# Reordering a fused graph-network kernel at its phase boundaries: the ysum copy first, statistics in two blocks, cosine groups moved

### What is the reference?

```python
h = relu(layernorm(x))
s = einsum('bid,bij->bjd', h, adj) / adj.sum(-1)[:, :, None]
x = x + relu(concat([h, s]) @ W.T + b)                # layer L0
h = relu(layernorm(x))
for i in range(3):                                    # layer L1
    h = h @ W_i + b_i
    nh = h / max(norm(h), 1e-12)
    cos = nh @ nh.T                                   # 1024 x 1024
    h = einsum('bpq,bqc->bpc', adj * cos, h)          # relu after it, but for i == 2
return x + h
```

### What does the change do?

Four things change. ScalarE's list in a slot now begins with the copy of ysum, ahead of mov_hi of two slots later. The layer-norm statistics of the entry (E_bn) are split into two blocks of four tiles, the first up to two ticks earlier than the second; those of the second layer norm are split in the same slot. In the last slot of a phase the six cosine matmuls of three slots ahead all stand ahead of the last low sums, where three stood ahead of them and three behind. In the first slot of a phase the six cosine matmuls stand ahead of the first high sums, where they stood behind them.

```diff
--- before.py
+++ after.py
@@ -57,6 +57,8 @@
 
     def later(self, s, ticks):
         want = self.tick(s) + ticks
+        while self.tick(s) > want:
+            s -= 1
         while self.tick(s) < want:
             s += 1
         return s
@@ -71,7 +73,8 @@
         s = free
         while self.tick(s) > self.tick(free) - 4:
             s -= 1
-        self.put("E_bn", g, s)
+        self.put("E_bn", g, self.later(s, -2))
+        self.put("E_bn2", g, s)
         self.put("E_root", g, self.later(s, 2))
         self.put("E_nrm", g, self.later(s, 3))
         self.put("E_h", g, self.later(s, 4))
@@ -346,13 +349,12 @@
 
         @block.tensor
         def _(pe):
-            def cosines(s, portion=slice(0, 6)):
-
+            def cosines(s):
                 q, (f, g) = s % NT, phase(s)
                 c = cos_item(s)
                 i = plan.cos_index[f, g] % 2
                 hi, lo = ht_hi[i], ht_lo[i]
-                if c >= 2 and portion.start == 0:
+                if c >= 2:
                     pe.wait_ge(ew_done, 2 * c - 2)
                 cols = slice(q * P, (q + 1) * P)
                 products = [(lo, hi), (hi, lo), (hi, hi)]
@@ -360,14 +362,13 @@
                     order = [(p, h) for h in range(2) for p in products]
                 else:
                     order = [(p, h) for p in products for h in range(2)]
-                for (sta, mov), h in order[portion]:
+                for (sta, mov), h in order:
                     if q == 0 and (sta, mov) == products[0]:
                         pe.wait_ge(stage_read[h], stage_nth["tr", (f, g)] + 1)
                     part = slice(h * HALF, (h + 1) * HALF)
                     mm = nc.tensor.matmul(gram[:, c % 2, part], sta[:, cols], mov[:, part],
                                           start=(sta is lo), stop=(sta is hi and mov is hi))
-                if portion.stop == 6:
-                    mm.then_inc(cos_done, 1)
+                mm.then_inc(cos_done, 1)
 
             def sum_high(s):
                 q, p = s % NT, s // NT
@@ -418,21 +419,19 @@
 
             pe.wait_ge(const_in, 16)
             for s in range(plan.first, plan.end):
+                ahead = 0 <= s + COS_AHEAD < SLOTS and is_cos(s + COS_AHEAD)
+                first = ahead and s > 0 and s % NT == 0
+                if first:
+
+                    cosines(s + COS_AHEAD)
                 if 0 <= s < SLOTS:
                     sum_high(s)
                     if s % NT > 0:
                         sum_low(s - 1)
-                ahead = 0 <= s + COS_AHEAD < SLOTS and is_cos(s + COS_AHEAD)
+                if ahead and not first:
+                    cosines(s + COS_AHEAD)
                 if 0 <= s < SLOTS and s % NT == NT - 1:
-
-
-                    if ahead:
-                        cosines(s + COS_AHEAD, slice(0, 3))
                     sum_low(s)
-                    if ahead:
-                        cosines(s + COS_AHEAD, slice(3, 6))
-                elif ahead:
-                    cosines(s + COS_AHEAD)
                 for g in plan.due("O_out", s):
                     product("O_out", g, lambda t, cols: yt[:, cols], (y_read, plan.pos[3, g] + 1))
                 for f, g in plan.due("H", s):
@@ -481,19 +480,21 @@
                 nc.vector.tensor_tensor(mov_lo[:, s % RING_LO, :], adj_tile(s),
                                         mov_hi[:, s % RING_HI, :].bitcast(F32), ALU.subtract).then_inc(lo_dve, 1)
 
-            def statistics(i, n, src, ready, at_least):
-
-                for h, ts, _ in HALVES:
-                    dve.wait_ge(ready[h], at_least)
-                    for t in range(NT)[ts]:
-                        b = nc.vector.bn_stats(bn6[i][:, t, :], src[:, t, :])
+            def statistics(i, n, h, src, ready, at_least):
+
+                ts = HALVES[h][1]
+                dve.wait_ge(ready[h], at_least)
+                for t in range(NT)[ts]:
+                    b = nc.vector.bn_stats(bn6[i][:, t, :], src[:, t, :])
                 b.then_inc(bn_done[i], 1)
-                dve.wait_ge(bn_done[i], n + 1)
-                for t in range(NT):
+                dve.wait_ge(bn_done[i], 2 * n + h + 1)
+                for t in range(NT)[ts]:
                     m = nc.vector.bn_aggr(mean[i][:, t, 0:2], bn6[i][:, t, :])
                 m.then_inc(mean_done[i], 1)
-                dve.wait_ge(mean_done[i], n + 1)
-                nc.vector.tensor_reduce(var[i][:, :], mean[i][:, :, 1:3], AX, ALU.add).then_inc(var_done[i], 1)
+                if h == 1:
+                    dve.wait_ge(mean_done[i], 2 * n + 2)
+                    nc.vector.tensor_reduce(var[i][:, :], mean[i][:, :, 1:3], AX, ALU.add)\
+                        .then_inc(var_done[i], 1)
 
             def inverse_root(i, n, to):
 
@@ -555,7 +556,8 @@
                             out=x1_sb[g % 4][:, ts, :], in0=stage[:, ts, :], scalar=0.0,
                             in1=x_sb[g % 2][:, ts, :], op0=ALU.max, op1=ALU.add).then_inc(stage_read[h], 1)
                 for g in plan.due("B_bn", s):
-                    statistics(1, plan.nth("B_bn", g), x1_sb[g % 4], stage_read, stage_nth["B_z", g] + 1)
+                    for h in range(2):
+                        statistics(1, plan.nth("B_bn", g), h, x1_sb[g % 4], stage_read, stage_nth["B_z", g] + 1)
                 for g in plan.due("B_nrm", s):
                     if plan.nth("B_nrm", g) > 0:
                         dve.wait_ge(second_h[1], plan.nth("B_nrm", g))
@@ -604,9 +606,9 @@
                         nc.vector.tensor_tensor(tiles(sta_lo[p % 2][:, cols]), src[:, ts, :],
                                                 tiles(sta_hi[p % 2][:, cols]).bitcast(F32), ALU.subtract)\
                             .then_inc(sta_lo_done[h], 1)
-                for g in plan.due("E_bn", s):
-                    n = plan.nth("E_bn", g)
-                    statistics(0, n, x_sb[g % 2], [x_in[g % 2]] * 2, 16 * (g // 2 + 1))
+                for h, step in enumerate(["E_bn", "E_bn2"]):
+                    for g in plan.due(step, s):
+                        statistics(0, plan.nth(step, g), h, x_sb[g % 2], [x_in[g % 2]] * 2, 16 * (g // 2 + 1))
                 for g in plan.due("E_nrm", s):
                     n = plan.nth("E_nrm", g)
                     if n > 0:
@@ -679,9 +681,6 @@
                 return stage_nth[{0: ("B_z", g), 1: ("H", (2, g)), 2: ("H", (3, g)), 3: ("O_out", g)}[f]]
 
             for s in range(plan.first, plan.end):
-                if 0 <= s + HI_AHEAD < SLOTS:
-                    high_part(s + HI_AHEAD)
-
                 for f, g in plan.due("y", s):
                     p = plan.pos[f, g]
                     if p > 0:
@@ -693,6 +692,9 @@
                             act.wait_ge(item_done, NT * (p + 1))
                         nc.scalar.activation(yt[:, cols], ysum[:, cols], ACT.Relu if f in (1, 2) else ACT.Copy)\
                             .then_inc(y_read[h], 1)
+                if 0 <= s + HI_AHEAD < SLOTS:
+                    high_part(s + HI_AHEAD)
+
                 for g in plan.due("B_root", s):
                     half_root(1, plan.nth("B_bn", g))
                 for g in plan.due("B_h", s):
```

### What does the profiler show before the change?

The page is one execution under the profiler, slowest core; times in us unless marked ns, Lnnn a source line. Parts: engine busy times, 40 slices in busy tenths (PEclk is TensorE's granted clock), DMA queues, the critical chain, the costliest instruction groups (busy, mean ns, idle before and its releaser), DMA issues.

```text
span 838.8 us, 11770 instructions
## 1 busy us (share of the span) xinstructions
PE 765.8 (91%) x3712; PEld 622.2 (74%) x3712; DVE 629.3 (75%) x1348; ACT 515.1 (61%) x1273; POOL 503.1 (60%) x388
## 2 busy tenths in 40 slices
PE   4958789899999999989899999989989999999997
PEld 3756578677777788867687788768777778888775
DVE  5858567869989677677888866778888867767774
ACT  6744655666694666657767555566668466565562
POOL 0006368751626888773363678876163678888886
PEclk9979999999999999999999999999999999999999
DMA  8982000004442260001543442000444220000001
GB/s 331 363 315 76 1 0 1 1 1 159 172 147 101 101 225 1 2 1 52 202 148 121 156 141 86 2 1 1 151 152 175 101 101 25 2 1 1 1 0 51
DMA packets 34254, 76.91 MB, mean 92 GB/s; under 512 B 1296, under 2 KB 17680, under 8 KB 34192
## 3 DMA queue, kind: packets, MB, share of 16 engines
q1 hardware_dynamic: 34192, 76.16, 25.5%
HBM read 71.96 MB, written 4.19 MB: 91 GB/s over the span
## 4 chain that ended last, share of the span: by engine, by line
PE 52%; DVE 26%; ACT 11%; issue 8%; POOL 2%; DMA 1%; ACTq 0%; DVEq 0%; POOLq 0%
PE gram L367 20%; PE ysum L389 17%; DVE ew L472 7%; PE ysum L398 7%; PE stage L414 6%; DVE sta_lo L604 4%; PE stage L416 3%; ACT mov_hi L640 3%; ACT val L658 3%; DVE mov_lo L481 3%; DVE bn L489 3%; ACT squares L724 2%; POOL mov_lo L762 2%; ACT yt L694 1%; DVE pair L503 1%
## 5 line engine op out<-in xcount | busy, mean ns | idle before, releaser
L762 POOL TENSOR_TENSOR mov_lo<-ew,mov_hi 128x512 fp32r<-128x512 f32 x384 | 502.9, 1335 | 327.9 <-ACT mov_hi L640 267.3
L640 ACT ACTIVATE mov_hi<-ew 128x512 fp32r<-128x512 f32 x384 | 228.9, 629 | 263.2 <-DVE ew L472 205.2
L472 DVE SCALAR_TENSOR_TENSOR ew<-gram,rnorm,adjt_sb 128x512 f32<-128x512 f32 x384 | 267.5, 742 | 91.5 <-PE gram L367 79.5
L389 PE MATMUL ysum<-mov_hi,sta_hi 128*128 128x512 f32 x512 | 176.0, 414 | 29.1 <-ACT yt L694 22.0
L389 PE MATMUL ysum<-mov_hi,sta_lo 128*128 128x512 f32 x512 | 165.4, 394 | 0.0
L398 PE MATMUL ysum<-mov_lo,sta_hi 128*128 128x512 f32 x512 | 158.2, 391 | 2.1 <-POOL mov_lo L762 1.4
L389 PEld LDWEIGHTS ysum<-mov_hi,sta_hi 128*128 128x128 f32 x512 | 91.2, 190 | 58.5 <-issue 38.7
L367 PE MATMUL gram<-ht_hi,ht_lo 128*128 128x512 f32 x384 | 127.2, 403 | 4.1 <-DVE ew L472 3.8
L367 PE MATMUL gram<-ht_lo,ht_hi 128*128 128x512 f32 x384 | 128.9, 397 | 0.0
L367 PE MATMUL gram<-ht_hi 128*128 128x512 f32 x384 | 124.7, 396 | 0.0
L398 PEld LDWEIGHTS ysum<-mov_lo,sta_hi 128*128 128x128 f32 x512 | 95.7, 188 | 26.1 <-POOL mov_lo L762 3.1
(11 more groups left out here) (43 smaller groups left out, 621.5 us busy)
## 6 DMA issues: line engine op xcount, KB each, us to landing
adj_sb<-in_adj SPq DMA_DIRECT2D x32, 1024.0 KB, 5.0
adjt_sb<-in_adj_t SPq DMA_DIRECT2D x32, 1024.0 KB, 4.8
x_sb<-in_x SPq DMA_DIRECT2D x8, 512.0 KB, 6.6
out<-x_sb SPq DMA_DIRECT2D x8, 512.0 KB, 3.2
cst<-in_consts SPq DMA_DIRECT2D x1, 640.0 KB, 5.0
```

Source lines behind the costliest of these rows:

```text
L389: mm = nc.tensor.matmul(ysum[:, part], sta[:, q * P:(q + 1) * P], mov_hi[:, s % RING_HI, part], start=(q == 0 and sta is hi), stop=False)
L472: nc.vector.scalar_tensor_tensor(out=ew[:, c % RING_EW, cols], in0=gram[:, c % 2, cols], scalar=rnorm[plan.cos_index[f, g] % 4][:, q:q + 1 ...
L640: nc.scalar.activation(mov_hi[:, s % RING_HI, cols], ew[:, c % RING_EW, cols], ACT.Copy)\
L762: nc.gpsimd.tensor_tensor(mov_lo[:, s % RING_LO, cols], ew[:, c % RING_EW, cols], mov_hi[:, s % RING_HI, cols].bitcast(F32), ALU.subtract)\
```

### What were the times without the change?

| what | value |
|---|---|
| median of 3 executions | 841.12 us (837.56 to 841.33) |
| the profiled execution: its own time, its span | 840.54 us, 838.8 us |
| mean granted TensorE clock, share of full | 0.976 |
| TensorE matmuls, busy | 765.8 us (91%), 3712 matmuls |
| VectorE, busy | 629.3 us (75%) |
| ScalarE, busy | 515.1 us (61%) |
| GpSimd, busy | 503.1 us (60%) |
| chain that ended last, by engine | TensorE 52%, VectorE 26%, ScalarE 11% |

### What happened to the run time?

Faster: a run takes 0.61% less time than it did.

The changed kernel took 836.09 us (median; 834.73 to 838.26) against 841.45 us for the kernel before (837.56 to 843.53): ratio 0.9939, 95% interval 0.9924 to 0.9955. That is 5.4 us faster, 0.6%, where 12 us were forecast; it lies inside the stated range of 819 to 839 us, and less than half of the forecast gain came.

What follows compares the result with a forecast made beforehand. The prediction took the kernel's middle as bound by TensorE, busy about 95 of every 100 us, the rest gaps. Its terms: 841 - 16 (copy wait) - 3 (statistics split) + 7 (mov_hi delay) = 829 us, range 819 to 839.

Steps and rivals of the forecast that it cites:

- the wait of the first highs for the copy (22.0 us): At phase starts, first high sums wait for ScalarE's ysum copy, 17 waits; earlier copy and whole cosine groups fill most.
- 16 us won from it: At phase boundaries, earlier copy and whole cosine groups together were counted to win 16 of the 22.0 us wait.
- The charge of 7 us: At seven boundaries into an adjacency-sum phase, mov_hi waits for the copy with no cosine group filling: about 1 us each.
- The 3 us for splitting the statistics: In the ew chain, spreading the entry's block of eight (1.56 us) saves perhaps 0.5 us for each of some six blocks.
- The rival: At all 31 boundaries, copy heading ScalarE's queue delays mov_hi and GpSimd's lows over 1 us; about 849 us; slower 0.10.

### Why the forecast gain was too large

Phases are written (f, g): f = 0 is the adjacency sum, 1 to 3 are the convolutions, g is the graph.

**The main cause.** The change holds two remedies for the same wait, and the second takes back most of what the first wins. The cosine order alone took 824.79 us, 17.2 us less than the kernel before (842.02 in that comparison). The copy of ysum ahead of mov_hi alone took 833.33 us. Both together took 835.73 us with the statistics in one block, and 836.09 us in the changed kernel. So, with the cosine order there, the copy at the head of ScalarE's slot costs 11 us (835.73 - 824.79 without the split; 836.09 - 824.98 with it). Taking the copy back to its old place only at boundaries with an adjacency sum brought 827.45 us: 8.6 of the 11 us are lost there.

**How it costs.** The boundary from (3,0) into the adjacency sum (0,3), timeline of the changed kernel (start us, us, engine, line, in brackets the idle time before and what ended it):

```profile
233.40 1.08 ACT L693 ACTIVATE yt<-ysum 128x512 f32<-128x512 f32 x2 [0.80 <-PE ysum L399]
234.37 1.06 ACT L648 ACTIVATE mov_hi<-adj_sb 128x1024 fp32r<-128x1024 f32 x1
...
235.56 1.23 DVE L480 TENSOR_TENSOR mov_lo<-adj_sb,mov_hi 128x1024 fp32r<-128x1024 f32 x1 [1.70 <-ACT mov_hi L648]
...
236.70 1.28 DVE L575 TENSOR_TENSOR val<-stage,cst 128x512 f32<-128x512 f32 x2
...
237.44 1.26 PE L417 MATMUL stage<-cst,yt 128*128 128x128 f32 x8 [1.20 <-DVE val L575]
```

The same boundary when only the copy is put behind mov_hi again:

```profile
227.24 1.05 ACT L648 ACTIVATE mov_hi<-adj_sb 128x1024 fp32r<-128x1024 f32 x1
...
228.28 1.06 ACT L696 ACTIVATE yt<-ysum 128x512 f32<-128x512 f32 x2
...
229.66 1.27 DVE L575 TENSOR_TENSOR val<-stage,cst 128x512 f32<-128x512 f32 x2
...
230.82 1.03 PE L417 MATMUL stage<-cst,yt 128*128 128x128 f32 x8
```

Read it as a chain through three engines that each keep their order. Two names are new: stage is the PSUM tile of TensorE's smaller products, and val is what VectorE makes of it for the next convolution. ScalarE has the copy at the head of its list, waits 0.80 us for TensorE's last lows, and writes mov_hi only after it, though the adjacency tile was there: the other run wrote that mov_hi ahead of the copy. VectorE has mov_lo next in its list and idles 1.70 us for that mov_hi; val, which needs nothing of it, stands behind mov_lo. TensorE's product of yt needs the stage that val reads, and idles 1.20 us. From the copy to the product it is 4.04 us with the copy first (237.44 - 233.40) and 2.54 us without (230.82 - 228.28): 1.50 us, and the phase (0,3) is 20.95 us long against 19.46. The three phases of this kind, (0,3), (0,5) and (0,7), lost 1.5 us each. The convolution after each lost 0.8 us more: there sta_hi, the high part of the next phase's stationary operand, stands on ScalarE behind the copy and the mov_hi halves that the copy held. Together these are 6.9 of the 8.6 us.

The Trainium skill, TensorE: Matmul & The Clock Gate (Architectural detail), says that the queues of ScalarE and VectorE are strictly first in, first out. The trace agrees: VectorE stood 1.70 us at mov_lo with val behind it.

The same order costs at one boundary between convolutions, from (1,0) into (1,1). With the copy ahead of mov_hi only between convolutions:

```profile
103.92 1.09 ACT L697 ACTIVATE yt<-ysum 128x512 f32<-128x512 f32 x2 [2.79 <-PE ysum L399]
...
104.89 1.15 ACT L642 ACTIVATE mov_hi<-ew 128x512 fp32r<-128x512 f32 x2
...
105.93 1.15 ACT L746 ACTIVATE sta_hi<-val 128x512 fp32r<-128x512 f32 x2
...
107.58 0.47 PE L390 MATMUL ysum<-mov_hi,sta_hi 128*128 128x512 f32 x1 [2.17 <-issue]
...
108.66 3.50 PE L415 MATMUL stage<-cst,yt 128*128 128x128 f32 x16
```

With the copy behind mov_hi everywhere:

```profile
102.89 1.09 ACT L696 ACTIVATE yt<-ysum 128x512 f32<-128x512 f32 x2 [0.93 <-PE ysum L399]
...
103.86 1.15 ACT L742 ACTIVATE sta_hi<-val 128x512 fp32r<-128x512 f32 x2
...
105.33 0.47 PE L390 MATMUL ysum<-mov_hi,sta_hi 128*128 128x512 f32 x1 [0.95 <-ACT sta_hi L742]
...
106.33 1.95 PE L415 MATMUL stage<-cst,yt 128*128 128x128 f32 x16
```

With the copy first, two halves of mov_hi stand between the copy and sta_hi, which starts 2.01 us after the copy instead of 0.97. TensorE's first high sums need sta_hi and the low part made from it, and wait 2.17 us instead of 0.95. Behind the longer wait the granted clock of 107.60 to 111.90 was 0.60, in the other run it stayed at 1.00, and the sixteen products took 3.50 us instead of 1.95. The phase (1,1) is 28.64 us long against 25.79. That is as much as all that is left of the 11 us, 2.5 (827.45 - 824.98).

**What the 17 us are made of.** They are not simply the wait that was filled. With the cosine order alone TensorE's wait for the copy fell by 19.2 us (22.0 - 2.8), but its wait of the cosines for ew grew from 3.8 to 14.3 us, and waits of 6.3 us in all for x_sb, the output of the first layer, appeared where there were none of this kind. In the profiled executions its time without a matmul fell by 8.2 us (838.8 - 765.8 before, 823.0 - 758.2 with it), and its busy time for the same 3712 matmuls by 7.6 us (765.8 - 758.2). As the matmuls are the same, the second part is put down to the clock, which was granted at 0.976 on the mean before and at 0.983 with the cosine order alone. By executions at one mean granted clock, 0.981, which took 837.55 and 837.58 us before and 826.15 us with the cosine order alone, some 11 of the 17 us come without the clock; this is an estimate from three executions. The 11 us that the copy first costs rest little on the clock by the same comparison: at 0.983, one execution each with the statistics in one block took 835.53 us with the copy first and 824.83 us without.

**Point by point.**

- The forecast that the wait of the first highs for the copy (22.0 us) would nearly vanish was right: 1.1 us were left. The forecast of 16 us won from it was close in size for the cosine order alone, which won 17.2 us and left 2.8 us of wait. In part that was luck: the forecast priced neither the new waits for ew and x_sb, which took back much of the filled wait, nor the clock, which gave time on top. Wrong was that the earlier copy helps together with the cosine order: only 2.8 us of wait were left for it to win.
- The charge of 7 us, 1 us for mov_hi behind the copy at each of seven boundaries into an adjacency sum, is the term that was mis-sized: the copy first cost 11 us. It was also in part put at the wrong places. At three of the seven boundaries the adjacency sum behind them lost 1.5 us, at the four others nothing (the phase (0,2) took 21.38 us, and 21.41 with the copy put back; (0,1), (0,4) and (0,6) are alike). The forecast reckoned with the delay of mov_hi alone; what sets the price is the in-order work behind mov_hi on ScalarE and VectorE (sta_hi, mov_lo, val), and it is paid at boundaries out of an adjacency sum and at one between convolutions as well.
- The 3 us for splitting the statistics did not come. With and without the split the times are 836.09 and 835.73 us, and beside the cosine order alone 824.98 and 824.79 us. With the copy first the time moved from one phase to the next: (2,2) was 1.2 us longer with the split, (2,3) 1.4 us shorter.
- The rival, copy first delaying mov_hi by over 1 us at all 31 boundaries so that it eats the gain, named the right mechanism and the wrong size: it took 11 us, not 31. Its 849 us do not follow from the forecast's own terms either, which give 853 (841 - 16 - 3 + 31).
- The measured parts make the sum: 17 us won by the cosine order, 11 given back by the copy first, nothing by the split, 6 us; 5.4 were measured.

**What stays open.** The convolutions (3,0), (3,2) and (3,4) were 1.4 to 1.7 us longer in the changed kernel than with the copy put back (27.99, 27.94 and 28.99 against 26.34, 26.37 and 27.63 us). TensorE waited 2.46 to 2.49 us for x_sb there instead of 2.10 to 2.13, and the clock fell behind that wait in all three, in the other run in one; why x_sb came later was not followed. The two cosine moves (ahead of the last lows, ahead of the first highs) were not run apart.

### What carries over to other kernels?

When two edits attack the same wait, price each alone and then the second on top of the first: what one has filled the other can't win again, and its cost stays. Ahead of putting an instruction at the head of an in-order engine's slot, ask when its producer is done and what stands behind it: work whose inputs are ready is held as long as the head waits, and so is everything behind it on the engines that it feeds. Here the wait on a busy TensorE was better filled with work of TensorE's own than by hurrying the engine that it waits for. And when a wait is gone, look further on in the trace whether it has come back at another instruction: here part of it did, at ew and x_sb.

### What did the runs show of the hardware?

A wait at a boundary can cost more than its length. TensorE of the kernel before, at the boundary from (0,2) to (3,0), by windows (columns: window and its us, busy us and number of matmuls, granted clock as a share of full, DMA share, GB/s):

```profile
209.00:211.30 2.30, 0.04 (x1) 1.00 0.88 354
211.30:215.40 4.10, 4.08 (x12) 0.59 0.78 296
215.40:220.00 4.60, 4.60 (x30) 1.00 0.44 145
```

and of the kernel with the cosine order alone, where the wait at this boundary was 0.75 us:

```profile
204.00:208.00 4.00, 4.00 (x27) 1.00 0.68 258
...
211.08:216.00 4.92, 4.92 (x18) 0.65 0.27 109
```

Behind 2.28 us without a matmul the granted clock of the next 4.1 us was 0.59, most of it at the lower level of 1.2 GHz, and the six cosine matmuls there took 2.57 us by the chain, where 1.36 us is usual. The forecast had priced the wait alone. With the cosine order alone the clock stayed at 1.00 behind the wait of 0.75 us, but in the same phase TensorE then waited 2.12 us for x_sb, and behind that the granted clock was 0.65. So here the wait and the lower clock only moved, and the phase (3,0) gained nothing (26.96 us before, 27.14 after). Nor did every wait of this length bring the lower clock: with the copy put back alone TensorE waited 2.10 us for x_sb up to 408.25, and the granted clock of the next 4.15 us was 1.00.

The Trainium skill, TensorE: Matmul & The Clock Gate (What's actually happening), says that an idle array falls to the lower of two clocks and that work brings it back. The windows of the kernel before agree, with 0.59 behind the wait and 1.00 after it; the wait of 2.10 us with 1.00 behind it shows that not every idle stretch here did so.
